# Attention's two ends re-ordered: first groups in halves, the last block finished tile by tile

## What was changed

Three places are edited. (1) At the start of attention the first group's shift, exponential and low part go in halves of 512 columns, the turning of the first block's maximum stands between the halves of the scores of group 9, and VectorE makes the low parts of groups 0 and 1. (2) In the last block VectorE makes every low part (from group 118 on), group 120 goes in halves too, TensorE sums into the score banks `s_ps` and need not wait until the sums of block 14 are taken, groups 126 and 127 keep their high parts in free slots of `p_lo`, and these two are weighed tile by tile. (3) The last block's epilogue runs for each 128-row tile by itself, from `finish`, with tiles of its own that take ring slots, and each tile has a store of its own; the epilogue of block 14 stands between the last block's shifts and low parts.

```diff
+    HALVED = (0, GB * LB)
+    HW = GW // 2
+    halves = [slice(0, HW), slice(HW, GW)]
+    END_HIGH = 7
+    END_ROWS, END_SELF = (NG - LAG_PV - 1) % RING, (NG - LAG_PV) % RING
...
+    def high(g):
+
+        return p_hi[:, g % 2] if g < NG - 2 else p_lo[:, (g - END_HIGH) % RING]
+
+    def own_values(e):
+        return e_in if e < LB else e_end
+
+    def sums(e, t):
+        return o_ps[:, t] if e < LB else s_ps[:, 0, 512 * t:512 * (t + 1)]
...
+            def end_in():
+                sp.wait_ge(pv_done, NG - LAG_PV)
+                sp.dma_start(mx_end, mx_rows[LB]).then_inc(end_loaded, 16)
+                sp.dma_start(x_end, x_rows[LB]).then_inc(end_loaded, 16)
+                sp.wait_ge(pv_done, NG - LAG_PV + 1)
+                sp.dma_start(e_end, e_dram[LB]).then_inc(end_self_loaded, 16)
...
+            for t in range(QT):
+                sp.wait_ge(end_rows, t + 1)
+                sp.dma_start(out_rows[LB][:, t], x_end[:, t]).then_inc(end_stored, 16)
+            sp.wait_ge(y_stored, 16 * LB)
+            sp.wait_ge(end_stored, 16 * QT)
...
+                if k0 == 0 and 0 in tiles:
+                    if p in HALVED:
+                        pe.wait_ge(half_lo_ready, HALVED.index(p) + 1)
+                    else:
+                        pe.wait_ge(lo_ready[p % 2], p // 2 + 1)
+                    if i == 0 and 0 < c < LB:
+                        pe.wait_ge(part_taken, QT * c)
+                    if i == 0 and c == LB:
+                        pe.wait_ge(masked, NG)
...
-            for t in range(STEPS):
-                if t < NG:
-                    scores(t)
-                chunk = t // GB - 1 if t % GB == 0 and 0 < t <= NG else None
-                if chunk is not None:
-                    turn_top(chunk)
-                if t >= LAG_PV:
-                    weigh(t - LAG_PV, 0)
-                if chunk is not None:
-                    spread_max(chunk)
-                if t >= LAG_PV:
-                    weigh(t - LAG_PV, 1)
+                return last
+
+            def weigh_all(p):
+                weigh(p, 0, GK // 2)
+                weigh(p, GK // 2, GK).then_inc(pv_done, 1)
+
+            for t in range(GB + 1):
+                scores(t)
+            scores(GB + 1, 0, GK // 2)
+            turn_top(0)
+            scores(GB + 1, GK // 2, GK)
+            spread_max(0)
+            for t in range(LAG_PV, NG):
+                scores(t)
+                if t % GB == 0:
+                    turn_top(t // GB - 1)
+                    weigh(t - LAG_PV, 0, GK // 2)
+                    spread_max(t // GB - 1)
+                    weigh(t - LAG_PV, GK // 2, GK).then_inc(pv_done, 1)
+                else:
+                    weigh_all(t - LAG_PV)
+
+            p = NG - LAG_PV
+            weigh(p, 0, GK // 2)
+            turn_top(LB)
+            weigh(p, GK // 2, GK).then_inc(pv_done, 1)
+            spread_max(LB)
+            for p in range(NG - LAG_PV + 1, NG - 2):
+                weigh_all(p)
+            for t in range(QT):
+                for p in range(NG - 2, NG):
+                    last = weigh(p, 0, GK, (t,))
+                last.then_inc(end_summed, 1)
...
+            def finish():
+                for t in range(QT):
+                    y = sum_end[:, t, 0:D]
+                    n = 8 * t
+                    dve.wait_ge(end_summed, t + 1)
+                    dve.wait_ge(base_made, QT * LB + t + 1)
+                    nc.vector.scalar_tensor_tensor(sum_end[:, t], sums(LB, t)[:, 0:OW], part_w[:, LB % 2, t, 0:1],
+                                                   e_end[:, t, ES:ES + OW], ALU.mult, ALU.add).then_inc(end_steps, 1)
+                    dve.wait_ge(end_steps, n + 1)
+                    nc.vector.scalar_tensor_tensor(y, blv[:], sum_end[:, t, D:OW], y, ALU.mult, ALU.add).then_inc(end_steps, 1)
+                    nc.vector.reciprocal(end_rden[:, t:t + 1], sum_end[:, t, D:OW]).then_inc(end_steps, 1)
+                    dve.wait_ge(end_steps, n + 3)
+                    dve.wait_ge(end_loaded, 32)
+                    nc.vector.scalar_tensor_tensor(y, y, end_rden[:, t:t + 1], mx_end[:, t],
+                                                   ALU.mult, ALU.max).then_inc(end_steps, 1)
+                    dve.wait_ge(end_steps, n + 4)
+                    nc.vector.tensor_tensor(y, y, x_end[:, t], ALU.add).then_inc(end_steps, 1)
+                    dve.wait_ge(end_steps, n + 5)
+                    nc.vector.bn_stats(end_stats[:, t], y).then_inc(end_steps, 1)
+                    dve.wait_ge(end_steps, n + 6)
+                    nc.vector.bn_aggr(end_moments[:, t], end_stats[:, t]).then_inc(end_steps, 1)
+                    dve.wait_ge(end_steps, n + 7)
+                    nc.vector.tensor_scalar(end_var[:, t:t + 1], end_moments[:, t, 1:2], EPS, None, ALU.add).then_inc(end_steps, 1)
+                for t in range(QT):
+                    dve.wait_ge(end_rstd_made, t + 1)
+                    nc.vector.tensor_scalar(x_end[:, t], sum_end[:, t, 0:D], end_moments[:, t, 0:1], end_rstd[:, t:t + 1],
+                                            ALU.subtract, ALU.mult).then_inc(end_rows, 1)
...
+                if t == GB:
+                    mask_scores(t)
+                    find_max(0)
+                    shift_scores(0)
+                    shift_scores(1)
+                    low_parts(0)
+                    continue
...
+                if t == NG - 1:
                     shift_scores(t - GB)
-                if LAG_EXP <= t < NG + LAG_EXP and (t - LAG_EXP) % 2 == 1:
                     low_parts(t - LAG_EXP)
-                if t < NG and 0 < i < GB - 1:
+                mask_scores(t)
+                if i == GB - 1:
+                    running_max(t)
+                    fold_max(t // GB)
+                if GB < t < 2 * GB - 1:
+                    shift_scores(t - GB + 1)
+                if 2 * GB <= t < NG - 1:
+                    shift_scores(t - GB)
+                if t == GB + 1:
+                    low_parts(1)
+                if LAG_EXP + 2 <= t < NG - 1 and (t - LAG_EXP) % 2 == 1:
+                    low_parts(t - LAG_EXP)
...
+            g = GB * LB
+            low_parts(g - 1)
+            find_max(LB)
+            shift_scores(g)
+            shift_scores(g + 1)
+            low_parts(g)
+            shift_scores(g + 2)
+            low_parts(g + 1)
+            shift_scores(g + 3)
+            base(LB - 1)
+            low_parts(g + 2)
+            shift_scores(g + 4)
+            row_max(LB)
+            low_parts(g + 3)
+            shift_scores(g + 5)
+            add_part(LB - 1)
+            low_parts(g + 4)
+            shift_scores(g + 6)
+            low_parts(g + 5)
+            shift_scores(g + 7)
+            merge(LB - 1)
+            low_parts(g + 6)
+            low_parts(g + 7)
+            base(LB)
+            add_rows(LB - 1)
+            moments(LB - 1)
+            norm_shift(LB - 1)
+            finish()
...
+            def halved_exponentials(g):
+                n = HALVED.index(g)
+                s, hi = ring[:, g % RING], p_hi[:, g % 2]
+                act.wait_ge(half_shifted, n + 1)
+                nc.scalar.activation(s[:, halves[0]], s[:, halves[0]], ACT.Exp).then_inc(half_exp_done, 1)
+                act.wait_ge(half_exp_done, n + 1)
+                if g > 1:
+                    act.wait_ge(pv_done, g - 1)
+                nc.scalar.activation(hi[:, halves[0]], s[:, halves[0]], ACT.Copy).then_inc(half_hi_ready, 1)
+                act.wait_ge(shifted, g + 1)
+                nc.scalar.activation(s[:, halves[1]], s[:, halves[1]], ACT.Exp).then_inc(exp_done, 1)
+                act.wait_ge(exp_done, g + 1)
+                nc.scalar.activation(hi[:, halves[1]], s[:, halves[1]], ACT.Copy).then_inc(hi_ready, 1)
...
+            halved_exponentials(GB * LB)
+            for g in range(GB * LB + 1, NG):
+                exponentials(g)
+                if g == GB * LB + 1:
+                    normalise(LB - 2)
+                if g == GB * LB + 2:
+                    take_part(LB - 1)
+                if g == GB * LB + 4:
+                    part_weights(LB)
+                    self_part(LB)
+            normalise(LB - 1)
...
+                if LAG_EXP < t < NG - 1 and (t - LAG_EXP) % 2 == 0:
                     low_parts(t - LAG_EXP)
                 if t % GB == 6 and t // GB + 1 < NB:
                     queries_low(t // GB + 1)
                 if (e := first_of(t, GB + 14)) is not None:
                     inverse_std(e)
+            inverse_std(LB - 1)
+            for t in range(QT):
+                pool.wait_ge(end_steps, 8 * (t + 1))
+                nc.gpsimd.tensor_tensor(end_rstd[:, t:t + 1], end_var[:, t:t + 1], consts[:, 0:1], ALU.pow).then_inc(end_rstd_made, 1)
```

More of the change, by code:

```diff
@@ L41 @@
 LAG_PV = 10
-STEPS = NG + LAG_PV
 LW = 512
@@ L530, in attention @@
     shift = sb("shift", [P, QT], FP32)
+    end_rden = sb("end_rden", [P, QT], FP32)
```

(134 more changed lines are left out.)

38 lines of the change are left out of this document (17 added, 21 removed).

## The program it belongs to

```python
lQ = masked_x @ Wlq;  lK = x @ Wlk;  lV = x @ Wlv + blv
gK = mean(x) @ Wgk;   gV = mean(x) @ Wgv + bgv
es = masked_x @ Wes;  eV = masked_x @ Wev + bev
local  = where(adj, lQ @ lK.T / 16, -1e9)              # 4096 x 4096
global_ = (masked_x @ Wgq) @ gK.T / 16                 # one column
m = max(max(local, axis=1), global_, es)
le, ge, ee = exp(local - m), exp(global_ - m), exp(es - m)
denom = sum(le) + ge + ee
res = (le @ lV + ge * gV + ee * eV) / denom
y = x + maximum(res, masked_x)
out = layernorm(y)                                     # over the 256 columns
```

## The kernel as it stood

| | |
|---|---|
| Median of three runs | 849.05 us (848.5 to 849.67) |
| Profiled execution's own time | 849.87 us |
| Its span in the profile | 848.0 us |
| TensorE matmul busy | 824.7 us, 97% |
| VectorE busy | 673.3 us, 79% |
| ScalarE busy | 368.2 us, 43% |
| GpSimd busy | 313.4 us, 37% |

### One profiled run, no edit

One profiled execution on the slowest core, in us unless ns is written; L12 is line 12 of the kernel. 1 busy time (PEld: TensorE's weight loads), 2 busy tenths in 40 slices (PEclk: granted clock), 3 DMA queues, 4 the chain that ended last, 5 costly groups with the idle time before them and its releaser, 6 DMA issues. The chain is left out here.

```text
span 848.0 us, 16115 instructions
## 1 busy us (share of the span) xinstructions
PE 824.7 (97%) x6726; PEld 815.5 (96%) x6726; DVE 673.3 (79%) x808; ACT 368.2 (43%) x466; POOL 313.4 (37%) x250
## 2 busy tenths in 40 slices
PE   9999989999999999999999999999999999999984
PEld 8998989999999999999999999999999999999874
DVE  6654787787978878787979788887879787878883
ACT  6533034444344444444444445344344344344463
POOL 0000424344443435343434434354434354343341
PEclk9999999999999999999999999999999999999998
DMA  9287111112112021112121111201111212112011
GB/s 305 87 268 269 50 57 38 51 45 63 50 45 63 27 70 36 58 50 63 51 57 51 53 55 50 60 25 57 57 57 50 61 47 63 48 35 64 7 50 37
DMA packets 50069, 57.89 MB, mean 68 GB/s; under 512 B 4560, under 2 KB 40016, under 8 KB 50000
## 3 DMA queue, kind: packets, MB, share of 16 engines
q1 hardware_dynamic: 49728, 56.64, 22.0%
q10 hardware_dynamic: 272, 0.26, 0.1%
HBM read 44.24 MB, written 12.65 MB: 67 GB/s over the span
## 5 line engine op out<-in xcount | busy, mean ns | idle before, releaser
L617 PE MATMUL s_ps<-q_in,k_hi 128*128 128x256 f32 x2048 | 373.1, 282 | 1.3 <-PEq L111 1.3
L617 PEld LDWEIGHTS s_ps<-q_in,k_hi 128*128 128x128 f32 x2048 | 315.6, 188 | 1.4 <-issue 1.4
L649 PE MATMUL o_ps<-v_hi,p_hi 128*128 128x258 f32 x1024 | 292.6, 286 | 6.3 <-POOL p_lo L867 4.4
L651 PE MATMUL o_ps<-v_hi,p_lo 128*128 128x258 f32 x1024 | 289.0, 282 | 0.0
L617 PE MATMUL s_ps<-q_in,k_lo 128*128 128x256 f32 x1024 | 288.5, 282 | 0.0
L650 PE MATMUL o_ps<-v_lo,p_hi 128*128 128x256 f32 x1024 | 287.9, 281 | 0.0
L808 ACT ACTIVATE ring<-ring 128x1024 f32<-128x1024 f32 x128 | 135.9, 1062 | 337.5 <-DVE ring L708 337.4
L859 POOL MEMSET ring<- 128x1024 f32 x128 | 121.9, 957 | 413.1 <-PE o_ps L651 330.7
L675 DVE COPY_PREDICATED ring<-mask_in,s_ps 128x1024 f32<-128x1024 uint8 x128 | 170.7, 1334 | 102.9 <-PE s_ps L617 102.9
L649 PEld LDWEIGHTS o_ps<-v_hi,p_hi 128*128 128x128 f32 x1024 | 193.6, 189 | 8.0 <-POOL p_lo L867 5.4
L650 PEld LDWEIGHTS o_ps<-v_lo,p_hi 128*128 128x128 f32 x1024 | 193.8, 189 | 0.0
(11 more groups left out here) (107 smaller groups left out, 541.5 us busy)
## 6 DMA issues: line engine op xcount, KB each, us to landing
mask_in<-in_mask SPq DMA_DIRECT2D x128, 128.0 KB, 2.2
self_values<-e_out SPq DMA_DIRECT2D x16, 260.0 KB, 3.2
e_in<-self_values SPq DMA_DIRECT2D x16, 260.0 KB, 2.7
stage<-in_mxT SPq DMA_DIRECT2D x8, 512.0 KB, 4.9
queries<-q_out SPq DMA_DIRECT2D x16, 256.0 KB, 3.5
q_raw<-queries SPq DMA_DIRECT2D x16, 256.0 KB, 3.3
mx_in<-in_mx SPq DMA_DIRECT2D x16, 256.0 KB, 2.7
y_rows<-in_x SPq DMA_DIRECT2D x16, 256.0 KB, 2.7
```

What stands on the lines that cost most here:

```text
L617: last = nc.tensor.matmul(s_ps[:, j % 2, QB * k:QB * (k + 1)], a[:, c, at], q_in[:, b % 2, h, c], start=(n == 0), stop=(n == len(steps) - 1))
L649: nc.tensor.matmul(o[:, 0:VW], p_hi[:, p % 2, at], v_hi[:, tile], start=first, stop=False)
L651: last = nc.tensor.matmul(o[:, 0:VW], p_lo[:, p % RING, at], v_hi[:, tile], start=False, stop=final)
```

## Timing with the edit

Faster: a run takes 1.1% less time than it did.

| | before | after |
|---|---|---|
| Median of four runs, us | 849.25 (848.5 to 849.67) | 839.26 (838.61 to 840.08) |
| Ratio, 95% interval | | 0.9888 (0.9877 to 0.9900) |
| Profiled execution's own time | 849.87 | 838.61 |
| Its span | 848.0 | 836.7 |
| TensorE matmul busy | 824.7 (97%) | 821.5 (98%) |

The kernel is 10.0 us faster by the medians. The two spans differ by 11.3 us, because the two profiled executions also differ by about 1.5 us ahead of attention, where the change edits nothing. To keep that out, three instructions that both kernels have are used as marks: VectorE's masked copy of the scores of group 7 (the last of block 0, ahead of the first edited step), the first matmul of group 0's weighing, and the last matmul of all.

A forecast was written before the change was run, and what follows sets the result against it. The prediction took TensorE to bound the kernel, never idle for 660 us in the middle. Savings of 2.3 us (start), 4.8 us (last ten groups) and 1.6 us (behind the last matmul) sum to 8.7 us: 840.3 us, within 837.3 to 843.5.

The forecast's parts named there:

- The start: Start of attention: halves of a group and an earlier turning cover TensorE's waits, giving about 2.3 us.
- all three waits: Start of attention: TensorE's waits of 1.0 us (folded maximum), 0.5 us (its spread), 0.8 us (GpSimd's first low part) all covered.
- caught up as forecast: Start of attention: VectorE falls behind by some two operations of 1.2 us, but catches up within a few groups.
- The tail: Last ten groups: of 5.5 us waiting for low parts and 1.0 us for a second turning, about 4.8 us go.
- GpSimd's 2.4 us against VectorE's 1.2 us: Last ten groups: GpSimd's part took about 2.4 us against VectorE's 1.2 us, given as a reason for the low-part waits.
- The banks: Before group 120: part of the gap was taking block 14's sums, made needless by other banks; no separate size given.
- The 1.7 us of waits that were to stay: Last ten groups: 1.7 us of TensorE's waits remain, mostly at groups 120 and 126.
- The epilogue: Behind the last matmul: 7.8 us from taking sums to the store's issue become 6.3 us to the last store, 1.6 us less.
- block 14's power: Before tile 0's epilogue: VectorE may stand still about 1 us for this power.
- the 6.3 us: End of the kernel: the expected time from the last matmul to the last store.
- the prediction had left that as it was: End of the kernel: the store's own 2.6 us to the end stays nearly unchanged.
- The other side: Last eight groups: VectorE's queue holds TensorE over a microsecond at each, starts tiles late, ends at 851 us; slower: 0.03.

## Review

### Why the prediction was right, and what was off in its terms

The prediction gave 840.3 us (837.3 to 843.5); the kernel took 839.26 us, against 849.25 us before. It added three pieces: 2.3 us at the start of attention, 4.8 us in TensorE's last ten groups, 1.6 us behind its last matmul. By marks that both traces have, the pieces were 2.48, 4.87 and 2.46 us.

**The main cause.** TensorE was idle at two places in a run that it otherwise fills (no idle time in the 660 us from 120 to 780 us in either profile), and the change took most of that idle time away: TensorE's waits fell from 2.3 to 0.2 us at the start of attention and from 6.5 to 2.2 us in its last ten groups. The largest piece is the last block. Four edits carry most of it: no low parts on GpSimd, the last block's sums in banks of their own, the low part of group 119 ahead of the shift of the next block's scores, and own slots for the last two high parts. With these four undone and all else kept, the kernel took 844.16 us and TensorE's waits in the last groups were back at 6.0 us. From its first weighing to its last matmul it then needed 5.07 us more, against 4.87 us more in the kernel before; but about 1.2 us of that (an estimate) was a stretch of 13 matmuls at a granted clock of 0.50, which the kernel before doesn't have there. So the four are worth about 3.9 us of the 4.87 us, and the rest is left for edits to the last block that weren't undone.

**The start: right.** The step said that all three waits (1.0 us for the maximum, 0.5 us for its spread, 0.8 us for GpSimd's first low part) would be covered. One wait of 0.2 us was left. With the start alone put back the kernel took 841.73 us, all three waits stood in the trace again, and nothing behind had changed. VectorE, which had more queued there, caught up as forecast: it was busy in all of the 6 us from 121 us on, but in 9.2 of the 12 us from 133 us on.

**The tail: the size was right, in part by luck, and the weight of the reasons wasn't.** The step put GpSimd's 2.4 us against VectorE's 1.2 us first. With only GpSimd's low parts put back, TensorE waited 2.5 us for that engine, yet its stretch grew by only 0.8 us, since VectorE's relief took other waits away (0.7 us at the turning, 0.3 us at group 121). The banks, which the step named as a part of the gap at group 120, were worth 0.8 us: by so much TensorE's stretch grew with the old banks put back alone. The largest single piece among those tried was one that the prediction didn't name: with VectorE's low part of group 119 again behind the search for the maximum and the shift of group 120, TensorE waited 2.5 us for it, and its stretch grew by 1.57 us. In the kernel before, the same order cost only 1.04 us of waiting. The changed kernel spreads the maximum behind all of group 118, so group 119 comes sooner; these two edits belong together.

The 1.7 us of waits that were to stay came out as 2.2 us: 0.7 us at the turning, 0.2 us at group 120, 0.3 us at group 121, 1.0 us at group 126. So the listed waits fell by 4.3 us and not by 4.8 us, and the stretch still shrank by 4.87 us, because a wait costs more than its listed length. Ahead of group 119 in the kernel before, two steps from matmul to matmul took 1.54 us (804.10 to 805.64 us) where 0.24 us is usual, with 1.04 us listed: about 0.26 us more. Seven waits became four, which by this estimate gives back some 0.8 us. The prediction had no such term, and its 0.5 us too few of waits was made good by it: that is luck. How much of the tail belongs to the slots of the last two high parts, and how much to the edits that were kept, is open.

**The epilogue: right in kind, 0.9 us too small.** The prediction had VectorE stand still about 1 us for block 14's power, then need 2.9 us for each tile, and 6.3 us from the last matmul's end to the last store. The trace shows a wait of 1.16 us and 2.85 us for each tile, but 5.8 us to the last normed row (828.73 to 834.49 us). How the 6.3 us were added up it doesn't say. By its own terms the tiles would begin 1.9 us ahead of the last matmul's end (2.9 us less 1 us), and 2.4 us would be left for what follows them; VectorE began only 1.2 us ahead, and the norms with the last power took 1.25 us (833.24 to 834.49 us). So the term that was too large is the work behind the two tiles. (7.8 less 6.3 us is 1.5 us, where it wrote 1.6.) And the last write landed 2.2 us after its row was ready, against 2.6 us in the kernel before (845.39 to 848.0 us): the prediction had left that as it was, though the store is of one tile now. With both tiles weighed together the kernel took 840.67 us and the last stretch grew by 1.2 us, so the tiles' order is about half of this piece.

**The other side didn't come.** The fear was that VectorE, with all low parts and block 14's epilogue, would hold TensorE for over a microsecond at each of the last groups. It did so at none: its one long wait is 1.0 us at group 126, behind the merge of block 14.

### What to carry to other kernels

When one engine is full in the middle of a run, read its waits at both ends group by group, and ask of each which other queue holds the operand and what stands ahead of it there; the order of two operations in a helper's queue (1.57 us here) can be worth more than a helper twice as fast (0.8 us). Undo such pieces together as well as one by one: three of them summed to 3.14 us alone, and with a fourth, which gave a buffer to what waited for one, to 5.07 us. Look at the granted clock before such a sum is read: about 1.2 us of the 5.07 us was matmuls at half the clock. Equal totals don't show equal causes; set the waits side by side, group by group. And compare two traces from a mark just ahead of the edit, or run-to-run differences in unedited code (1.5 us here) are booked as gain.

### What the runs showed of the hardware

VectorE's small operations can take several times their length while GpSimd is at a subtraction with two operands. In the kernel with GpSimd's low parts back in the last block, VectorE's bias step and its copy of four columns show it, beside GpSimd's two operations:

```profile
808.32 2.38 POOL L1059 TENSOR_TENSOR p_lo<-ring,p_hi 128x1024 fp32r<-128x1024 f32 x1 [3.70 <-ACT p_hi L989]
...
809.45 1.28 DVE L811 COPY tops<-ring 128x4 f32<-128x4 f32 x1
...
820.52 2.41 POOL L1059 TENSOR_TENSOR p_lo<-ring,p_lo 128x1024 fp32r<-128x1024 f32 x1 [3.01 <-ACT p_lo L989]
...
820.70 2.90 DVE L833 SCALAR_TENSOR_TENSOR total<-blv,total 128x256 f32<-128x256 f32 x2
```

The copy ends at 810.73 us, just behind GpSimd's operation (810.70 us); in the changed kernel, with no GpSimd operation beside it, it took 0.16 us. Of the pair of bias operations the first took 2.50 us and the second 0.48 us; in the changed kernel the pair took 0.87 us. The Trainium skill, SBUF — State Buffer, section "Who interferes with whom", says that a VectorE instruction with two SBUF inputs contends, over a pair of ports that the two engines share, with a GpSimd instruction that reads SBUF. It says the same of a VectorE copy in a two-port mode, where whoever issues first keeps these ports for its whole length. The row of the bias operation, which has two SBUF inputs, agrees with the first (2.50 us instead of 0.48 us); the copy's end at that of GpSimd's operation is as the second has it, but in which mode it ran no row shows. So part of what GpSimd's low parts cost is paid by VectorE.

The stretch ahead of attention, the same code in all kernels, differed by up to 1.6 us between profiled executions: group 7's scores were copied at 107.31 us in the kernel before, and between 105.76 and 107.38 us in the changed kernel and the six made from it. In the kernel before, the first value matmuls started 0.21 us apart until about 10.5 us, in the changed kernel 0.12 us apart from 6.74 us on, for example at about 7 us, before and then after:

```profile
7.06 0.41 PE L419 MATMUL v_ps<-wlv_lo,k_hi 128*128 128x256 f32 x1
7.28 0.41 PE L419 MATMUL v_ps<-wlv_hi,k_lo 128*128 128x256 f32 x1
```

```profile
6.85 0.28 PE L418 MATMUL v_ps<-wlv_hi,k_lo 128*128 128x256 f32 x1
6.97 0.28 PE L418 MATMUL v_ps<-wlv_hi,k_hi 128*128 128x256 f32 x1
```

The granted clock of the stretch from 6 to 10.5 us reads 1.00 (the level of 2.4 GHz) in both profiles, though the spacing differs by nearly a factor of two. The kernel with group 119's low part late has the long spacing too, though its start is that of the changed kernel, and its copy of group 7 comes at 107.38 us; so this isn't the change's doing. What makes the difference wasn't tried. In the kernel with four pieces undone the same spacing of 0.21 us does go with a reading of 0.50.

The same wait isn't always followed by the same clock. TensorE waited 2.51 us at group 119 in two kernels; in the one with four pieces undone its clock then read 0.50 from 804 to 806 us, in the one with that low part alone late 1.00 from 804 to 808 us. Each is a single profiled execution; what decides it isn't shown.
